# The last stage of a graph and mixer block: which engine scales, normalises and adds the residual

## The chip, the core and the metric

The kernel runs on one core of a Trainium2 chip. The metric is the time of one execution on the device in microseconds (us). Of the kernel before, three executions are shown: 1532.58, 1532.64 and 1529.76 us, with a median of 1532.58. The profile is of one further execution, which took 1528.06 us, with a span of 1526.5 us from the first instruction to the last.

## The reference

`x` has 1250 rows of 1024 values. Cut to what matters here:

```python
xn = layernorm(x)
gnn:  h = sigmoid(xn @ wenc.T + benc); hout = segment_sum((h @ conv)[src] * w, dst) + h @ lin.T
      p = hout @ wdec.T + bdec
mix:  o = num / den                                  # linear attention over Q, K, V of xn
      a = layernorm(o) * ga + ba
      m = a + gelu(a @ W1 + b1) @ W2 + b2 + xn
x2 = x + p + m
out = x2 + ffn(layernorm(x2))                        # 8 experts, 256 tokens each, chosen by a router
```

For each tile of rows the last stage before the router thus needs the residual `x + xn + bdec + b2 + a`. Since `xn` is `(x - mean) * rstd`, the first part is `x * (1 + rstd) - mean * rstd`, one scaling of x by two values of each row.

## The kernel before

The 1250 rows are ten tiles of 128 (the last has 98). Five products with 1024x1024 matrices come first, each over all ten tiles, with the edge sums of the graph part between them. The stage that the change touches is the loop over the ten tiles that follows (`final_turns`, which calls a `fin_step(t, u)` of each engine; t is the tile, u = t % 2). The router and the experts come after it.

There is no planner: each engine has its own list of instructions in an order written by hand, and waits on semaphores. In a tile of the last stage:

- TensorE (`fin_step` from L2239): the product with W1 (24 matmuls, values split into a high and a low half, `s3_ready`), the attention product of the next tile (`attention`, L2203, `s1_ready`), four transposes of the Gelu (L2255, `s4_ready`), the product with wdec (24 matmuls), the transposes of the tile before's `xf` (L2225, `s6_ready`), the product with W2 (24 matmuls), inside which, after three quarters, the transposes of the next tile's `at` stand (`turn_a`, L2218, `s2_ready`). When W2 is done, `fin_ready` is raised. The logits of the tile before follow (L2235, `s7_ready`).
- VectorE (`fin_step` from L1343): adds the MLP's bias (L1346), divides the next tile's attention and takes its layer norm (`attention_norm`, L1286), writes the low half of the Gelu (L1349, placed inside it) and of `at` (`a_low`, L1328), adds the residual to the accumulated product (L1361, which makes x2 in `z0`), reads the logits of the tile before (L1372), and takes the layer norm of x2 into `xf` (L1368).
- ScalarE (`fin_step` from L1832): the Gelu (L1834), its high half (L1837), the copy of the turned `xf` (L1846), the high half of the turned `at` (`a_high`, L1830).
- GpSimd (`fin_step` from L729): waits for `fin_ready` of the tile before, splits the graph part's tile into halves (L733, L735), and then works on the residual in the tile `rest` (the buffer `wraw`, two halves in turn): copies the tile's two scalars (L741), scales x (L743), adds the row of biases `bsum` (L746), and adds the activation `at` (L749, `rest_ready`).
- SyncE issues the loads and stores: the graph part of the next tile, `pq` for the attention, the store of x2, the load of x two tiles ahead, the store of `xf`, in this order.

`z0` holds first the divided attention and then x2; `tp` in PSUM holds first the turned `xf` and then the turned `at`.

A layer norm's statistics are `layer_norm_stats` (L828): two `bn_stats` over 512 values each, `bn_aggr`, four small instructions that make a first guess of the inverse root, and three Newton steps of two instructions each on 128x1 columns (L850 and L852), with a wait on `ln_step` ahead of each. A layer norm takes 11 counts of `ln_step`; `ln_of(t, n)` says how many layer norms precede the one named.

Of the kernel before, what the change touches and what calls it, by code (L numbers as in the profile page):

```python
# [9 lines left out]
ALU = mybir.AluOpType  # L10
# [3 lines left out]
P = 128  # L14
ds = bass.ds


def build(nc, x, src, dst, edge_weight, wenc, benc, wdec, bdec, conv_w, lin_w,
# [42 lines left out]
    with ExitStack() as ctx:  # L61
# [250 lines left out]
        LN_STEPS = 11  # L312
# [8 lines left out]
        LN0 = T  # L321
# [76 lines left out]
        def wait_alone(e, s, value):  # L398


            e.wait_ge(s, value)
            e.sem_inc(wait_passed, 1)

# [244 lines left out]
        def _(pool):  # L648
# [80 lines left out]
            def fin_step(t, u):  # L729
# [80 lines left out]
        def _(dve):  # L810
# [17 lines left out]
            def layer_norm_stats(z, l):  # L828
# [4 lines left out]
                n = LN_STEPS * l  # L833
# [12 lines left out]
                for k in range(3):  # L846
                    r, t = nw[:, 3 + 2 * k:4 + 2 * k], nw[:, 4 + 2 * k:5 + 2 * k]
                    to = rstd[:, :] if k == 2 else nw[:, 5 + 2 * k:6 + 2 * k]
                    dve.wait_ge(ln_step, n + 5 + 2 * k)
                    dve.scalar_tensor_tensor(t, r, nw[:, 1:2], r, ALU.mult, ALU.mult).then_inc(ln_step, 1)  # L850
                    dve.wait_ge(ln_step, n + 6 + 2 * k)
                    dve.scalar_tensor_tensor(to, t, 1.5, r, ALU.add, ALU.mult).then_inc(ln_step, 1)  # L852
                dve.wait_ge(ln_step, n + LN_STEPS)

            def norm_x(t):
                u = t % 2
                dve.wait_ge(raw_loaded[u], 16 * (t // 2 + 1))
                layer_norm_stats(raw[:, u, :], t)
# [427 lines left out]
            def attention_norm(t, between=None):  # L1286
# [22 lines left out]
                layer_norm_stats(z0, ln_of(t, 0))  # L1309
# [10 lines left out]
            def ln_of(t, n):  # L1320

                if n == 0:
                    return LN0 if isinstance(t, int) and t == 0 else 2 * t + (LN0 - 1)
# [1088 lines left out]
```

## Time and profile before

| | us |
|---|---|
| median of the runs shown (lowest, highest) | 1532.58 (1529.76, 1532.64) |
| the profiled execution | 1528.06 |
| its span | 1526.5 |
| TensorE busy in the span | 1339.5 (88%) |
| VectorE busy | 894.6 (59%) |
| ScalarE busy | 585.6 (38%) |
| GpSimd busy | 505.5 (33%) |
| the ten tiles, from the first L1361 to the last | 1001.55 to 1232.80 |

Busy time is a mean over stages of different kinds, so it doesn't say what a stage waits for. The views used below are the busy time by stretch, the waits (who waited for whom), the timeline (instructions in order of time, with the idle time ahead of them in brackets), the chain of waits that ended last, and the groups by line. PE is TensorE's matmuls, PEld its weight loads, DVE is VectorE, ACT is ScalarE, POOL is GpSimd. The names of buffers are those of the program's tensors: `za` holds `z0` and `at`, `zn` holds `bsum` and `xf`, `wraw` holds `rest`.

### The profile page before, as it was taken

How to read it: one execution, taken by the hardware profiler on the slowest of the kernel's cores; microseconds unless marked ns; L12 is line 12 of the kernel's file. 1: busy time of each engine (PE TensorE's matmuls, PEld its weight loads, DVE VectorE, ACT ScalarE, POOL GpSimd, SP SyncE). 2: the span in 40 equal slices, each digit the busy share in tenths (PEclk: the TensorE clock that was granted, in tenths of full speed). 3: DMA queues.
4: the chain of work that ended last, by engine and by line, in shares of the span. 5: the costliest groups of instructions: out<-in, count | busy, mean ns of one | idle time of the engine just before them, and what ended most of it. 6: DMA issues, size and time to landing. Idle time of an engine off the chain costs nothing.

```text
span 1526.5 us, 18840 instructions
## 1 busy us (share of the span) xinstructions
PE 1339.5 (88%) x6831; PEld 1136.0 (74%) x6831; DVE 894.6 (59%) x1734; ACT 585.6 (38%) x877; POOL 505.5 (33%) x375
## 2 busy tenths in 40 slices
PE   3699999999999999999899973588989854999996
PEld 3588777778888888888678862477777654898995
DVE  4466478766666435645144544577676746666762
ACT  2233255555655545545243431011111120555562
POOL 0000165645654656665233310233232400112111
PEclk9799999999999999999999995699999965899999
DMA  4443467777777666876365334223232122678894
GB/s 157 135 151 148 137 212 197 190 233 219 231 216 235 177 191 183 265 200 160 92 207 165 114 105 116 69 76 107 65 112 73 72 80 97 214 223 252 262 253 79
DMA packets 85115, 246.93 MB, mean 162 GB/s; under 512 B 16294, under 2 KB 31432, under 8 KB 85034
## 3 DMA queue, kind: packets, MB, share of 16 engines
q1 hardware_dynamic: 46736, 139.86, 27.8%
q0 software_dynamic: 20624, 69.53, 19.1%
q10 hardware_dynamic: 17674, 36.48, 6.4%
q8 instruction: 48, 0.79, 0.2%
q14 instruction: 33, 0.27, 0.1%
HBM read 181.90 MB, written 63.93 MB: 161 GB/s over the span
## 4 chain that ended last, share of the span: by engine, by line
PE 65%; DVE 14%; issue 9%; DMA 7%; ACT 4%; POOL 1%; ACTq 0%; POOLq 0%; DVEq 0%; SPq 0%
PE acc L2163 8%; PE acc L2164 8%; PE acc L2166 8%; DVE nw L850 3%; PE acc L2342 2%; PE acc L2343 2%; PE acc L2344 2%; PE mB L2057 2%; PE mB L2058 2%; DMA kv_sb<-in_L_gnn_wenc_dram 1%; PE tp L2044 1%; PE acc L2265 1%; PE acc L2266 1%; PE acc L2267 1%; DMA kv_sb<-in_L_gnn_lin_weight_dram 1%
## 5 line engine op out<-in xcount | busy, mean ns | idle before, releaser
L2163 PE MATMUL acc<-W,xh_all 128*128 128x512 f32 x800 | 320.6, 401 | 1.1 <-POOL xl_all L662 1.1
L2164 PE MATMUL acc<-W,xh_all 128*128 128x512 f32 x800 | 313.2, 392 | 0.0
L2166 PE MATMUL acc<-W,xl_all 128*128 128x512 f32 x800 | 247.9, 391 | 0.0
L673 POOL DMA_INDIRECT W<-h_d,edge_cols x170 | 168.7, 992 | 173.7 <-PE mB L2058 130.5
L662 POOL TENSOR_TENSOR xl_all<-raw,xh_all 128x1024 fp32r<-128x1024 f32 x50 | 120.2, 2404 | 301.3 <-ACT xh_all L1670 295.4
L1005 DVE SCALAR_TENSOR_TENSOR W<-W,edge_cols 128x500 fp32r<-128x500 f32 x170 | 114.4, 736 | 115.9 <-ACT W L1737 115.7
L2163 PEld LDWEIGHTS acc<-W,xh_all 128*128 128x128 f32 x800 | 151.2, 189 | 32.0 <-POOL xl_all L662 1.6
L2166 PEld LDWEIGHTS acc<-W,xl_all 128*128 128x128 f32 x800 | 150.7, 188 | 32.4
L2164 PEld LDWEIGHTS acc<-W,xh_all 128*128 128x128 f32 x800 | 151.4, 189 | 29.8 <-issue 0.5
L1737 ACT ACTIVATE W<-W,edge_cols 128x500 fp32r<-128x500 f32 x170 | 106.5, 703 | 107.3 <-PE mB L2058 102.9
L920 DVE TENSOR_TENSOR W<-wraw,W 128x1024 fp32r<-128x1024 f32 x48 | 77.0, 1616 | 45.7 <-ACT W L1633 45.6
L1670 ACT CAST xh_all<-raw 128x1024 fp32r<-128x1024 f32 x50 | 52.6, 1052 | 107.6 <-PE acc L2166 100.7
L2342 PE MATMUL acc<-xh_all,W 128*128 128x256 f32 x256 | 76.0, 297 | 2.4 <-DVE xl_all L1503 2.4
L2343 PE MATMUL acc<-xh_all,W 128*128 128x256 f32 x256 | 75.3, 294 | 0.0
L2344 PE MATMUL acc<-xl_all,W 128*128 128x256 f32 x256 | 75.2, 294 | 0.0
L1079 DVE SCALAR_TENSOR_TENSOR za<-acc,bias 128x1024 f32<-128x1024 f32 x30 | 36.7, 1223 | 55.4 <-PE acc L2166 55.3
L780 POOL DMA_INDIRECT raw<-xf_d,kv_sb x16 | 15.8, 985 | 159.5 <-PE tp L2332 86.2
L1633 ACT CAST W<-wraw 128x1024 fp32r<-128x1024 f32 x48 | 49.5, 1044 | 41.4 <-DMA wraw<-in_L_mix_Wfq_dram 7.5
L683 POOL DMA_INDIRECT hout_d<-kv_sb,row_i x34 | 62.0, 1824 | 5.7 <-issue 5.7
L733 POOL CAST xh_all<-ot 125x512 fp32r<-125x512 f32 x10 | 6.1, 611 | 171.8 <-PE acc L2282 163.1
L791 POOL DMA_INDIRECT out_dram<-ot,kv_sb x16 | 25.4, 1586 | 100.9 <-DMA out_dram<-ot,kv_sb 72.5
L850 DVE SCALAR_TENSOR_TENSOR nw<-nw 128x1 f32<-128x1 f32 x90 | 54.3, 603 | 3.2
(401 smaller groups left out, 3043.2 us busy)
## 6 DMA issues: line engine op xcount, KB each, us to landing
wraw<-in_L_ffn_w_dram SPq DMA_DIRECT2D x32, 512.0 KB
raw<-xT_d SPq DMA_DIRECT2D x30, 512.0 KB, 3.6
za<-in_L_ffn_w_dram SPq DMA_DIRECT2D x16, 512.0 KB
zn<-in_L_ffn_w_dram SPq DMA_DIRECT2D x16, 512.0 KB
xT_d<-ot ACTq DMA_DIRECT2D x10, 512.0 KB, 2.6
qT_d<-ot ACTq DMA_DIRECT2D x10, 512.0 KB, 5.1
kT_d<-ot ACTq DMA_DIRECT2D x10, 512.0 KB, 4.7
raw<-kT_d SPq DMA_DIRECT2D x10, 512.0 KB, 4.5
```

Source lines behind the costliest of these rows:

```text
L662: nc.gpsimd.tensor_tensor(xl[n % 2], raw[:, n % 2, :], xh[n % 2].bitcast(F32), ALU.subtract).then_inc(x_lo, 1)
L673: nc.gpsimd.indirect_dma_start(rows_at(v, k).bitcast(F32), None, h2_d[:, :], bass.IndirectOffsetOnAxis(ap=src_t[:, c:c + 1].bitcast(U32), ...
L850: dve.scalar_tensor_tensor(t, r, nw[:, 1:2], r, ALU.mult, ALU.mult).then_inc(ln_step, 1)
L920: dve.tensor_tensor(slot_lo(s), wraw[:, c % 2, :], slot_hi(s).bitcast(F32), ALU.subtract).then_inc(w_split, 1)
L1005: dve.scalar_tensor_tensor(rows_at(v, k), rows_at(v, k).bitcast(F32), w_t[:, c:c + 1], rows_hi_at(k).bitcast(F32), ALU.mult, ALU.subtract) ...
L1737: act.activation(rows_hi_at(k), rows_at(v, k).bitcast(F32), ACT.Copy, scale=w_t[:, c:c + 1]).then_inc(row_hi, 1)
L2163: pe.matmul(to, xh[u][:, xk], slot_hi(s, 512 * h, 512 * h + 512), start=k == 0, stop=False)
L2164: pe.matmul(to, xh[u][:, xk], slot_lo(s, 512 * h, 512 * h + 512), start=False, stop=False)
L2166: last = pe.matmul(to, xl[u][:, xk], slot_hi(s, 512 * h, 512 * h + 512), start=False, stop=k == KD - 1)
L2342: pe.matmul(to, slot_hi(s, w, w + P), xh_all[:, xk], start=k == 0, stop=False)
L2343: pe.matmul(to, slot_lo(s, w, w + P), xh_all[:, xk], start=False, stop=False)
L2344: last = pe.matmul(to, slot_hi(s, w, w + P), xl_all[:, xk], start=False, stop=k == KD - 1)
```

## The change

- Three instructions of 128x1024 become ScalarE activations (Identity with a scale and a bias from a column each): the scaling of x (was L743 on GpSimd), the application of the attention's layer norm (was L1314 on VectorE), and that of x2's (was L1368 on VectorE).
- The scaling of x for tile t+1 stands in ScalarE's step of tile t, behind `a_high(t+1)`; then follows the norm of x2. The application of the attention's norm of tile t+1 stands ahead of the copy of the turned `xf`.
- GpSimd keeps the split of the graph part and the addition of the bias row. Its copy of the two scalars, its scaling and its addition of `at` go.
- VectorE adds `at` to the residual, in `add_a(t+1)`, at the end of tile t, behind the norm statistics of x2 and the reading of the logits (which changes places with the statistics).
- In the layer norms of this stage a Newton step has three instructions: L850 is split into two `tensor_tensor`. A 15th count is for a new instruction that makes minus mean times rstd, the bias of the activation. The layer norms of x at the start keep their 11 steps.
- VectorE waits for `xf_ready` before it writes `z0` again.

```diff
-        LN_STEPS = 11
+        LN_STEPS, LN_TAIL = 11, 15
...
+        def ln_of(t, n):
+
+            if n == 0:
+                return LN_STEPS * T + LN_TAIL * (0 if isinstance(t, int) and t == 0 else 2 * t - 1)
+            return LN_STEPS * T + LN_TAIL * (2 * T - 1 if is_last(t, T) else 2 * t + 2)
...
                 nc.gpsimd.tensor_tensor(ol_, ho_raw, oh_.bitcast(F32), ALU.subtract).then_inc(ho_split, 1)
                 r = TAIL if is_last(t, T) else P
-                if isinstance(t, int):
-                    pool.wait_ge(x_loaded[u], 16 * (t // 2 + 1))
-                else:
-                    wait_alone(pool, x_loaded[u], 8 * t + (16 - 8 * u))
-                nc.gpsimd.tensor_copy(xs2[:, :], x_scale[:, ds(2 * t, 2)]).then_inc(xs_ready, 1)
                 wait_alone(pool, xs_ready, t + 1)
-                nc.gpsimd.tensor_scalar(rest[0:r, u, :], rest[0:r, u, :], xs2[0:r, 0:1], xs2[0:r, 1:2], ALU.mult,
-                                        ALU.add).then_inc(rest_step, 1)
-                pool.wait_ge(rest_step, 2 * t + 1)
                 nc.gpsimd.tensor_tensor(rest[0:r, u, :], rest[0:r, u, :], bsum[0:r], ALU.add).then_inc(rest_step, 1)
-                pool.wait_ge(rest_step, 2 * t + 2)
-                pool.wait_ge(a_ready, t + 1)
-                nc.gpsimd.tensor_tensor(rest[0:r, u, :], rest[0:r, u, :], at[0:r], ALU.add).then_inc(rest_ready, 1)
-
-            pool.wait_ge(x_scaled, 1)
+
...
+                    if steps == LN_STEPS:
+                        dve.wait_ge(ln_step, n + 5 + 2 * k)
+                        dve.scalar_tensor_tensor(t, r, nw[:, 1:2], r, ALU.mult, ALU.mult).then_inc(ln_step, 1)
+                        dve.wait_ge(ln_step, n + 6 + 2 * k)
+                    else:
+                        dve.wait_ge(ln_step, n + 5 + 3 * k)
+                        dve.tensor_tensor(t, r, r, ALU.mult).then_inc(ln_step, 1)
+                        dve.wait_ge(ln_step, n + 6 + 3 * k)
+                        dve.tensor_tensor(t, t, nw[:, 1:2], ALU.mult).then_inc(ln_step, 1)
+                        dve.wait_ge(ln_step, n + 7 + 3 * k)
                     dve.scalar_tensor_tensor(to, t, 1.5, r, ALU.add, ALU.mult).then_inc(ln_step, 1)
...
+                    dve.wait_ge(ln_step, n + steps - 1)
+                    dve.scalar_tensor_tensor(nw[:, 9:10], mv[:, 0:1], -1.0, rstd[:, 0:1], ALU.mult, ALU.mult).then_inc(
+                        ln_step, 1)
...
                     dve.wait_ge(x2_stored, 16 * t - 16)
+                    dve.wait_ge(xf_ready, t - 1)
...
-                unless_first(dve, t, s2_ready, t)
-                unless_first(dve, t, rest_ready, t)
-                dve.tensor_scalar(at, z0, mv[:, 0:1], rstd[:, 0:1], ALU.subtract, ALU.mult).then_inc(a_norm, 1)
...
+            def add_a(t, u):
+                r = TAIL if is_last(t, T) else P
+                dve.wait_ge(rest_step, t + 1)
+                dve.wait_ge(a_ready, t + 1)
+                dve.tensor_tensor(rest[0:r, u, :], rest[0:r, u, :], at[0:r], ALU.add).then_inc(rest_ready, 1)
...
                 dve.tensor_tensor(z0, acc[1][:, :], rest[:, u, :], ALU.add).then_inc(x2_ready, 1)
+                dve.wait_ge(x2_ready, t + 1)
+                layer_norm_stats(z0, ln_of(t, 1), LN_TAIL)
                 if not (isinstance(t, int) and t == 0):
                     read_logits(t - 1)
-                dve.wait_ge(x2_ready, t + 1)
-                layer_norm_stats(z0, ln_of(t, 1))
-                unless_first(dve, t, s6_ready, t)
-                unless_first(dve, t, xf_stored, 16 * t)
-                dve.tensor_scalar(xf, z0, mv[:, 0:1], rstd[:, 0:1], ALU.subtract, ALU.mult).then_inc(xf_ready, 1)
+                if not is_last(t, T):
+                    add_a(t + 1, 1 - u)
...
             a_low(0)
-            dve.wait_ge(bsum_ready, 1)
+            add_a(0, 0)
...
+            def scale_x(t, u):
+                r = TAIL if is_last(t, T) else P
+                if isinstance(t, int):
+                    act.wait_ge(x_loaded[u], 16 * (t // 2 + 1))
+                else:
+                    wait_alone(act, x_loaded[u], 8 * t + (16 - 8 * u))
+                act.activation(rest[0:r, u, :], rest[0:r, u, :], ACT.Identity, bias=x_scale[0:r, ds(2 * t + 1, 1)],
+                               scale=x_scale[0:r, ds(2 * t, 1)]).then_inc(xs_ready, 1)
+
+            def apply_a(t):
+                wait_alone(act, ln_step, ln_of(t, 0) + LN_TAIL)
+                unless_first(act, t, s2_ready, t)
+                unless_first(act, t, rest_ready, t)
+                act.activation(at, z0, ACT.Identity, bias=nw[:, 9:10], scale=rstd[:, 0:1]).then_inc(a_norm, 1)
+
+            def apply_xf(t):
+                wait_alone(act, ln_step, ln_of(t, 1) + LN_TAIL)
+                unless_first(act, t, s6_ready, t)
+                unless_first(act, t, xf_stored, 16 * t)
+                act.activation(xf, z0, ACT.Identity, bias=nw[:, 9:10], scale=rstd[:, 0:1]).then_inc(xf_ready, 1)
+
...
                 act.copy(hh_all[:, :], mB[:, :]).then_inc(g_hi, 1)
+                if not is_last(t, T):
+                    apply_a(t + 1)
                 if not (isinstance(t, int) and t == 0):
                     turned_xf(t - 1)
                 if not is_last(t, T):
                     a_high(t + 1)
+                    scale_x(t + 1, 1 - u)
+                apply_xf(t)
...
+            act.wait_ge(x_scaled, 1)
+            apply_a(0)
             a_high(0)
+            scale_x(0, 0)
             final_turns(act, fin_step)
```

## Rows read from the trace of the kernel before

**Rows 1.** Busy us by stretch: bounds, length, PE, PEld, DVE, ACT, POOL, granted clock, DMA

```profile
core 0 of [0], span 1526.5 us
...
1053.10:1078.00 24.90, 22.52 (x126) 19.19 (x126) 19.35 (x43) 3.25 (x4) 7.98 (x6) 1.00 0.29 95
1078.00:1104.70 26.70, 24.22 (x127) 20.45 (x126) 19.44 (x44) 3.24 (x4) 8.00 (x7) 0.94 0.28 88
...
1001.50:1232.80 231.30, 206.83 (x1080) 174.52 (x1080) 166.35 (x370) 28.20 (x35) 72.67 (x59) 0.96 0.25 83
```

**Rows 2.** The waits between 975 and 1232 us: in total us, times, longest us

```profile
PE mB L2255 <- ACT ot L1834: 24.2, 9, 4.2
```

**Rows 3.** The timeline of one tile, VectorE, GpSimd and TensorE (start us, us)

```profile
1053.12 1.21 DVE L1361 TENSOR_TENSOR za<-acc,wraw 128x1024 f32<-128x1024 f32 x1
1053.17 1.28 POOL L735 TENSOR_TENSOR xl_all<-ot,xh_all 125x512 fp32r<-125x512 f32 x1
...
1054.37 1.29 DVE L831 BATCH_NORM_STATS2 bn<-za 128x6 f32<-128x512 f32 x2
...
1056.08 2.40 POOL L746 TENSOR_TENSOR wraw<-wraw,zn 128x1024 f32<-128x1024 f32 x1
...
1056.68 1.80 DVE L850 SCALAR_TENSOR_TENSOR nw<-nw 128x1 f32<-128x1 f32 x1
...
1058.55 2.37 POOL L749 TENSOR_TENSOR wraw<-wraw,za 128x1024 f32<-128x1024 f32 x1
1058.72 2.22 DVE L850 SCALAR_TENSOR_TENSOR nw<-nw 128x1 f32<-128x1 f32 x1
...
1062.35 0.68 DVE L1346 TENSOR_TENSOR ot<-mB,edge_cols 128x512 f32<-128x512 f32 x1
...
1063.75 0.66 PE L2255 MATMUL mB<-ident,ot 128*128 128x128 f32 x4 [2.38 <-ACT ot L1834]
```

**Rows 4.** The chain of waits, from that tile into the next (start us, us)

```profile
1074.95 0.89 PE tp L2218 x8
...
1078.05 0.97 DVE za L1361
```

**Rows 5.** The timeline of VectorE at the last tile, with GpSimd idle

```profile
1232.80 1.22 DVE L1361 TENSOR_TENSOR za<-acc,wraw 128x1024 f32<-128x1024 f32 x1 [10.94 <-PE acc L2282]
...
1234.51 1.28 DVE L831 BATCH_NORM_STATS2 bn<-za 128x6 f32<-128x512 f32 x2
...
1236.81 0.22 DVE L850 SCALAR_TENSOR_TENSOR nw<-nw 128x1 f32<-128x1 f32 x1
1237.06 0.16 DVE L852 SCALAR_TENSOR_TENSOR nw<-nw 128x1 f32<-128x1 f32 x1
...
1238.15 0.81 DVE L1368 TENSOR_SCALAR zn<-za,mv,rstd 128x1024 f32<-128x1024 f32 x1
```

**Rows 6.** L920 of VectorE: durations ns min/median/max over the execution

```profile
L920 DVE TENSOR_TENSOR W<-wraw,W x48: 1211/1225/3698, 79.3 to 912.5; 128x1024 fp32r<-128x1024 f32 x48
```

**Rows 7.** Groups of ScalarE's instructions over the whole execution (busy us, mean ns)

```profile
L1670 ACT CAST xh_all<-raw 128x1024 fp32r<-128x1024 f32 x50 | 52.6, 1052 | 107.6 <-PE acc L2166 100.7 <-DVE ot L1132 2.9 <-DVE kv_sb L915 1.8
...
L1799 ACT ACTIVATE ot<-zn,ones 128x1024 f32<-128x1024 f32 x10 | 11.5, 1151 | 0.2
...
L1689 ACT ACT_TABLE_LOAD x1 | 1.3, 1283 | 0.0
```

**Rows 8.** The timeline at the first two tiles, VectorE, then TensorE

```profile
966.35 0.25 DVE L850 SCALAR_TENSOR_TENSOR nw<-nw 128x1 f32<-128x1 f32 x1
...
974.18 1.94 PE L2218 MATMUL tp<-ident,za 128*128 128x128 f32 x8 [12.29 <-DVE za L1318]
...
988.38 0.23 DVE L1290 TENSOR_SCALAR rden<-acc 128x6 f32<-128x6 f32 x2 [1.03 <-PE mA L2203]
...
996.75 1.22 DVE L1318 TENSOR_TENSOR za<-za,bias 128x1024 f32<-128x1024 f32 x1
...
998.28 1.04 PE L2218 MATMUL tp<-ident,za 128*128 128x128 f32 x8
```

More of the change, by code:

```diff
@@ L320, in build @@
         TANHS = ("FK", "FQ")
-        LN0 = T
         HT = T // 2
@@ L826, in then, with layer_norm_stats @@
                 dve.wait_ge(dve_chain, n_chain[0])
-            def layer_norm_stats(z, l):
+            def layer_norm_stats(z, n, steps=LN_STEPS):
                 for h in range(2):
@@ L848, in layer_norm_stats @@
                     to = rstd[:, :] if k == 2 else nw[:, 5 + 2 * k:6 + 2 * k]
-                    dve.wait_ge(ln_step, n + 5 + 2 * k)
-                    dve.scalar_tensor_tensor(t, r, nw[:, 1:2], r, ALU.mult, ALU.mult).then_inc(ln_step, 1)
-                    dve.wait_ge(ln_step, n + 6 + 2 * k)
-                    dve.scalar_tensor_tensor(to, t, 1.5, r, ALU.add, ALU.mult).then_inc(ln_step, 1)
-                dve.wait_ge(ln_step, n + LN_STEPS)
+                    if steps == LN_STEPS:
[8 more added lines that the diff above has]
+                        dve.wait_ge(ln_step, n + 7 + 3 * k)
+                    dve.scalar_tensor_tensor(to, t, 1.5, r, ALU.add, ALU.mult).then_inc(ln_step, 1)
+                if steps == LN_STEPS:
+                    dve.wait_ge(ln_step, n + LN_STEPS)
+                else:
+                    dve.wait_ge(ln_step, n + steps - 1)
+                    dve.scalar_tensor_tensor(nw[:, 9:10], mv[:, 0:1], -1.0, rstd[:, 0:1], ALU.mult, ALU.mult).then_inc(
+                        ln_step, 1)
             def norm_x(t):
@@ L857, in norm_x @@
                 dve.wait_ge(raw_loaded[u], 16 * (t // 2 + 1))
-                layer_norm_stats(raw[:, u, :], t)
+                layer_norm_stats(raw[:, u, :], LN_STEPS * t)
                 dve.tensor_copy(xstat[:, 2 * t:2 * t + 1], mv[:, 0:1])
@@ L1308, in attention_norm @@
                     between()
-                layer_norm_stats(z0, ln_of(t, 0))
+                layer_norm_stats(z0, ln_of(t, 0), LN_TAIL)
                 if isinstance(t, int) and t == 0:
                     dve.wait_ge(ba_b1_loaded, 32)
-                unless_first(dve, t, s2_ready, t)
-                unless_first(dve, t, rest_ready, t)
-                dve.tensor_scalar(at, z0, mv[:, 0:1], rstd[:, 0:1], ALU.subtract, ALU.mult).then_inc(a_norm, 1)
                 dve.wait_ge(a_norm, t + 1)
@@ L1318, in attention_norm @@
                 dve.tensor_tensor(at, at, bias[:, 1, :], ALU.add).then_inc(a_ready, 1)
-            def ln_of(t, n):
-                if n == 0:
-                    return LN0 if isinstance(t, int) and t == 0 else 2 * t + (LN0 - 1)
-                return (LN0 + 2 * T - 1) if is_last(t, T) else 2 * t + (LN0 + 2)
             def a_low(t):
@@ L1360, in fin_step @@
                     dve.wait_ge(x2_stored, 16 * T - 16)
+                    dve.wait_ge(xf_ready, T - 1)
                 dve.tensor_tensor(z0, acc[1][:, :], rest[:, u, :], ALU.add).then_inc(x2_ready, 1)
+                dve.wait_ge(x2_ready, t + 1)
+                layer_norm_stats(z0, ln_of(t, 1), LN_TAIL)
                 if not (isinstance(t, int) and t == 0):
                     read_logits(t - 1)
-                dve.wait_ge(x2_ready, t + 1)
-                layer_norm_stats(z0, ln_of(t, 1))
-                unless_first(dve, t, s6_ready, t)
-                unless_first(dve, t, xf_stored, 16 * t)
-                dve.tensor_scalar(xf, z0, mv[:, 0:1], rstd[:, 0:1], ALU.subtract, ALU.mult).then_inc(xf_ready, 1)
+                if not is_last(t, T):
+                    add_a(t + 1, 1 - u)
             def read_logits(t):
@@ L1830, in a_high @@
                 act.copy(ah, tp[:, :]).then_inc(a_hi, 1)
+            def scale_x(t, u):
+                r = TAIL if is_last(t, T) else P
+                if isinstance(t, int):
+                    act.wait_ge(x_loaded[u], 16 * (t // 2 + 1))
+                else:
+                    wait_alone(act, x_loaded[u], 8 * t + (16 - 8 * u))
[11 more added lines that the diff above has]
+                act.activation(xf, z0, ACT.Identity, bias=nw[:, 9:10], scale=rstd[:, 0:1]).then_inc(xf_ready, 1)
             def fin_step(t, u):
```

1 line of the change is left out of this document (removed).

## The prediction

> **What bounds the kernel now.** I read the page first: TensorE is busy for most of the span, so a change on VectorE, ScalarE and GpSimd pays only where TensorE waits for them. The diff touches one stage, the ten tiles between about 955 and 1239 us. The busy time by stretch shows how that stage runs [rows 1]: from one addition of L1361 to the next it takes 24.9 to 25.1 us at a granted clock of 1.00 in four full tiles, and 26.5 to 26.7 us at 0.94 in four others; with the last one (25.0 us at 0.93) nine intervals make 231.3 us. VectorE has 19.4 us of work in each, ScalarE 3.3 us, GpSimd 8.0 us, so none is full; TensorE has 22.5 us in a fast one.
>
> The view of waits gives TensorE's largest gap a name [rows 2]: nine times the transposes of the Gelu (L2255) wait for ScalarE, 24.2 us in all, 4.2 us of them in the last tile, where no attention product fills the gap. The timeline says why [rows 3]. Two small instructions on a 128x1 column (L850) take 1.80 and 2.22 us, each just until a GpSimd addition ends (L746 at 1058.48, L749 at 1060.92). The same instruction takes 0.22 us when GpSimd is idle [rows 5]. VectorE is therefore late for the MLP bias (L1346 at 1062.35), the Gelu follows, and TensorE stands for 2.38 us. From L2255 to the next L1361 it is then TensorE, the copy and the split, 1078.05 - 1063.75 = 14.30 us [rows 3, 4]. So the tile's cycle is 10.63 us from L1361 to L2255 (1063.75 - 1053.12), mostly VectorE, plus 14.30 us, mostly TensorE.
>
> **The change, part by part: the 10.63 us.** New path from the start of L1361 to L2255:
> - to the start of the statistics 1.25, and from there to the first small instruction of the Newton steps 2.31 [rows 3]. The reading of the logits moves behind the statistics.
> - GpSimd. Its copy of two scalars, its scaling and its last addition are gone. Its bias addition, 2.40 us, has its input already, since ScalarE scaled x during TensorE's last products of the tile, and so starts behind L735, at about 54.5, and ends at 56.9. The first small product starts at 56.68: 0.22 us of stall, where there were 3.6 us (1.80 + 2.22 less twice 0.22).
> - Each Newton step was two instructions, 0.45 us: 1.34 us for three, 1236.81 to 1238.15 [rows 5]. It becomes three without a pointer operand; L852, such a one, starts nothing else for 0.20 us (1237.06, 0.16 long, and the 0.04 that I read between it and its follower). Three times 0.60 is 1.80.
> - the new instruction for minus mean times rstd is of L850's form: 0.25. The logits: 0.20, an estimate from the same small forms.
> - the addition of the activation to the residual, now on VectorE with both inputs in SBUF: the form of L920, 1.225 us at its median [rows 6], 1.26 with the gap. GpSimd is idle by then.
> - L1346 to L2255 as now, 1.40 [rows 3]. L1368 (0.81) leaves VectorE. ScalarE does it beside the addition, and must be ready for the Gelu: its start is at 1.25+2.31+0.22+1.80+0.25+0.05 = 5.88, its end at 7.13, and the Gelu is wanted at about 8.0. Hidden; cover lost, it costs what it is late.
> Sum: 1.25+2.31+0.22+1.80+0.25+0.20+1.26+1.40 = 8.69, which is 1.94 less. The cycle is 8.69 + 14.30 = 22.99 us; TensorE's own floor is 1078.05 - 1053.12 - 2.38 = 22.55, so 0.44 us of gap are left.
>
> **The price of the new ScalarE instructions.** A cast of 128x1024 from SBUF takes 1.05, an Identity with one pointer operand 1.15 [rows 7]; the new three have two pointers, so by the same step 1.25 (bounds 1.15 and 1.35). The attention norm is applied so too. Its path to turn_a grows by 0.45 (Newton) + 0.25 (minus mean) + 1.25 + 0.05 - 0.84 (L1314, a twin of L1368, with its gap) = 1.16 us. Behind that waiting instruction stand, on ScalarE, the copy of the transposed xf, a_high and the scaling of x; each is wanted later, or is on the same path anyway. In the second tile VectorE runs freely now: L1290 at 988.38, last addition over at 997.97, turn_a at 998.28 [rows 8]. With 1.16 more it is over at 999.13, 10.75 us behind L1290. In the later tiles of the new kernel L1290 starts 0.4 us before L2255 (at TensorE's last attention product), and turn_a comes 11.20 behind L2255 (1074.95 - 1063.75 [rows 3, 4]): ready at 10.4, 0.8 us to spare. In the first cycle, which has no transpose of xf, it is 0.9 us too late, and that is paid.
>
> The second wait that is added, VectorE's for xf before z0 is written again, is met about 1.5 us before (7.13 against 8.4 and later). SP's store of xf comes 2 us sooner with it; its loads of the next tiles stand behind it, and are wanted most of a tile later.
>
> **Start and end.** First tile: L850 at 966.35, turn_a at 974.18 [rows 8]. GpSimd now has to wait for ScalarE's scaling, so that its scaling and bias addition no longer lie on the statistics: 966.46 (L735's form over) + 1.80 + 0.22 + 0.05 + 1.25 + 0.05 + 2.49 (two additions of 1.226) + 0.13 = 972.45: 1.7 us gained. After the last tile nothing hides xf: its end was 1238.96, 6.16 behind L1361 [rows 5]; it becomes 1.25+2.31+1.80+0.22+0.05+1.25 = 6.88, 0.7 us lost, as the statistics no longer wait for the logits but have 1.16 more to do.
>
> **The clock.** Four intervals took 1.6 to 1.7 us more, at 0.94 [rows 1]: 0.06 of 26.6 us is 1.6 us, and TensorE's busy time grows by the same (24.22 against 22.52), so the lower of the two levels was granted for a stretch of each. The gap at L2255 is the one place in a tile where TensorE stands still for long. With 0.44 us of it I expect no such stretch: 4 times 1.65 is 6.6. In the last tile the gap falls from 4.2 to about 2.3 us, between the two cases: half of 1.65, 0.8.
>
> **Sum:** -1.7 + 0.9 - 9 x 1.94 - 6.6 - 0.8 + 0.7 = -25.0 us. The profiled execution took 1528.06 us (span 1526.5 and 1.56 around it), which gives 1503.1; it is 4.5 below the median of the runs shown, 1532.58. The difference carries over: 1507.6 us as the next median, and 1507 because each of the handovers above is rounded up.
>
> **Two rules of the skill against this.** L920, all in SBUF, has a maximum of 3.70 against 1.225, one GpSimd addition more [rows 6]. The Trainium skill (SBUF — State Buffer, Who interferes with whom) says that any VectorE instruction with two SBUF inputs shares a read interface with GpSimd, and that the second to start blocks fully. By that rule the split into tensor_tensor is no escape, and is a loss of 0.45; the trace agrees in L920's maximum. If the split did escape, the cycle would be 0.22 shorter.
> L1799 (Identity) runs ten times between the Tanh passes, which have a single table load [rows 7]. The Trainium skill (ScalarE: Activation LUTs, Table sets: the hidden batching unit) says that cheap functions, identity among them, are in every set. Gelu beside Identity no row here shows, so a reload is a rival below.
>
> **Rivals.**
> - The clock stays as it is (18 in 100). For: the lower level also appears in half the tiles only, so its cause is not the gap alone. Against: both kinds of tile have the same gap, and it shrinks to a fifth. Then -25.0 + 7.4 = -17.6: 1515.
> - ScalarE reloads its table in each tile, 1.28 us (5 in 100). Before Gelu the load stands behind xf's end at 7.13: the Gelu starts at 8.41 instead of 8.0, 0.4 a tile, 3.6 in all; the one before the attention norm is hidden. 1511.
> - The gap closes fully, TensorE's floor (8 in 100): 9 x 0.44 = 4 less, 1503.5.
> - The handovers through ScalarE cost so much that turn_a is late by 1 us in every tile (4 in 100): 8 us back, 1515.
> - The other side: GpSimd's addition starts just ahead of the first small product and blocks it for all of its 2.4 us (4 in 100). The path becomes 8.69 + 2.2 = 10.9 against 10.63, 0.3 a tile more; the clock's loss stays; with 0.9 and 0.7 and without the gain at the start it is +4, 1537. It decides from 1.94 us of stall on. Against it: GpSimd starts by fin_ready and VectorE's path by the copy behind it, both tied to the same event, with 2.2 us between.
> - The change doesn't bite: L1346 waits for something that stood behind it, as the attention of TensorE or the store of x2, and the period stays within 0.2% (4 in 100). The waits [rows 2] name only ScalarE's Gelu.
>
> **How the numbers follow.** The forecast has 57 in 100, with 1502 to 1512 for the unknown prices (ScalarE 0.1, the small instructions 0.05 each, clock of the last tile). The range takes in the floor, the reload and the clock's rival, each with some 2.5 us for the level of the runs: 1500 to 1518. A difference under 0.2%, 3 us, can't be told from none. Faster 92, same 4, slower 4.
>
> **What would show it.** L850's successors at 0.15 to 0.25 us, at most one stall, of some 0.2 us, per tile; L2255's wait at about 0.5 us in eight tiles; intervals of 23.0 us at clock 1.00; turn_a without a wait from the third tile on; no second table load for Gelu. The prediction is wrong if intervals stay above 24 us, or if TensorE's wait moves to turn_a.

## The result, and the profile after

The changed kernel takes 1497.34 us at the median of four executions (1496.62 to 1498.50); the kernel before took 1532.07 us beside it (1529.76 to 1532.64). The ratio is 0.9777, with a 95% interval of 0.976 to 0.9794: 34.7 us less. The sign and the waits that would go were forecast, but the size was not: 25 us were expected for 34.7, and 1507 us, with a range that ended at 1500, for 1497.34. The kernel is 9.7 us faster than forecast. The traced execution took 1497.37 us with a span of 1495.8, 30.7 us less than the one before.

Where the 30.7 us went is read off four marks in the two traces: the first attention product, the first and the last residual addition (L1361, now L1364), and the end of the span.

| stretch (us) | before | after | difference | forecast |
|---|---|---|---|---|
| up to the first attention product | 958.1 | 959.5 | +1.4 | 0 |
| from there to the first residual addition | 43.5 | 42.9 | -0.6 | -1.7 + 0.9 = -0.8 |
| nine intervals to the last residual addition | 231.3 | 201.3 | -30.0 | -24.9 |
| from there to the end | 293.7 | 292.2 | -1.5 | +0.7 |

Only the third row is clear of scatter: the other stretches differ by as much or more between traces of one kernel (last table of the next section).

The busy time by stretch, of two intervals and of all nine (bounds, length, then PE, PEld, DVE, ACT, POOL busy, the granted clock, the DMA share and GB/s):

```profile
1024.50:1047.10 22.60, 22.57 (x127) 19.13 (x126) 16.42 (x50) 6.75 (x8) 4.25 (x4) 1.00 0.32 105
...
1047.10:1069.70 22.60, 22.60 (x127) 19.15 (x126) 16.45 (x50) 6.78 (x8) 4.25 (x4) 1.00 0.32 104
...
1002.30:1203.60 201.30, 199.10 (x1080) 168.19 (x1080) 140.09 (x430) 57.54 (x61) 38.95 (x31) 1.00 0.28 96
```

These answer to [rows 1]: 22.6 us for 24.9 or 26.7, the granted clock 1.00 throughout, ScalarE with 6.8 us of work a tile for 3.3, GpSimd 4.3 for 8.0. The last interval, with no attention product in it, took 20.88 us for 24.96.

The timeline of one tile, all engines in order of time (start us, us), answers to [rows 3, 4]:

```profile
1023.28 1.24 ACT L1840 ACTIVATE wraw<-wraw,x_scale 128x1024 f32<-128x1024 f32 x1
...
1024.56 1.22 DVE L1364 TENSOR_TENSOR za<-acc,wraw 128x1024 f32<-128x1024 f32 x1
...
1025.83 2.40 POOL L743 TENSOR_TENSOR wraw<-wraw,zn 128x1024 f32<-128x1024 f32 x1
...
1028.12 0.16 DVE L847 TENSOR_TENSOR nw<-nw 128x1 f32<-128x1 f32 x1
...
1028.31 0.16 DVE L849 TENSOR_TENSOR nw<-nw 128x1 f32<-128x1 f32 x1
...
1029.86 0.16 DVE L856 SCALAR_TENSOR_TENSOR nw<-mv,rstd 128x1 f32<-128x1 f32 x1
...
1029.98 0.17 DVE L1374 TENSOR_TENSOR score<-mA,rb_row 128x8 f32 x1
...
1030.09 1.23 DVE L1343 TENSOR_TENSOR wraw<-wraw,za 128x1024 f32<-128x1024 f32 x1
...
1030.22 1.24 ACT L1853 ACTIVATE zn<-za,nw,rstd 128x1024 f32<-128x1024 f32 x1 [5.70 <-DVE nw L856]
...
1031.23 0.68 DVE L1348 TENSOR_TENSOR ot<-mB,edge_cols 128x512 f32<-128x512 f32 x1
...
1031.95 0.63 ACT L1857 ACTIVATE ot<-ot 128x512 f32<-128x512 f32 x1 [0.48 <-DVE ot L1348]
...
1032.64 0.64 PE L2285 MATMUL mB<-ident,ot 128*128 128x128 f32 x4
...
1032.84 0.23 DVE L1294 TENSOR_SCALAR rden<-acc 128x6 f32<-128x6 f32 x2 [0.93 <-PE mA L2233]
...
1040.03 1.25 ACT L1847 ACTIVATE za<-za,nw,rstd 128x1024 f32<-128x1024 f32 x1 [6.12 <-DVE nw L856]
...
1042.57 1.22 DVE L1320 TENSOR_TENSOR za<-za,bias 128x1024 f32<-128x1024 f32 x1
...
1043.44 0.39 PE L2312 MATMUL acc<-W,hw_all 128*128 128x512 f32 x1
...
1043.85 1.09 PE L2248 MATMUL tp<-ident,za 128*128 128x128 f32 x8
```

Three things are to be seen here. First, GpSimd's one addition (L743) runs from 1025.83 to 1028.23, and the first small product (L847) starts at 1028.12 and takes 0.16 us like all others: no stall is left where there were 1.80 and 2.22 us [rows 3]. ScalarE scales x (L1840) ahead of that, and applies the norm of x2 (L1853) beside VectorE's addition L1343. Second, the Gelu (L1857) starts at 1031.95 and L2285 follows the attention product with no idle time in brackets: it starts 8.08 us behind L1364 (1032.64 - 1024.56), where it was 10.63. Third, at the bottom, VectorE's last addition for `at` (L1320) ends at 1043.79, after TensorE's last product had started at 1043.44, and the transposes L2248 start at 1043.85. The margin there is gone, as the waits of the stage show (in total us, times, longest us):

```profile
PE tp L2248 <- DVE za L1320: 11.3, 2, 10.5
...
PEld tp L2248 <- DVE za L1320: 4.2, 8, 1.2
...
PE mB L2285 <- ACT ot L1857: 1.7, 1, 1.7
```

TensorE's weight loads for L2248 wait in eight places; 1.2 us is the longest, the second tile's. The one wait of L2285 that is left, 1.7 us, is in the last tile, where it was 4.2 [rows 2].

### The profile page after: what moved, and what is told of

Read it like the earlier page. It is cut to its first block, busy times and chain, and to the rows that moved or that the text cites. A ratio compares the mean times of both kernels' runs of the same rounds, so it can differ in the third digit from the quotient of the medians.

```text
span 1495.8 us, 18980 instructions
## 1 busy us (share of the span) xinstructions
PE 1332.4 (89%) x6831; PEld 1129.6 (76%) x6831; DVE 865.3 (58%) x1804; ACT 621.2 (42%) x907; POOL 467.8 (31%) x345
## 4 chain that ended last, share of the span: by engine, by line
PE 71%; DVE 10%; issue 7%; DMA 6%; ACT 3%; POOL 1%; ACTq 0%; POOLq 0%; SPq 0%; DVEq 0%
PE acc L2193 9%; PE acc L2194 9%; PE acc L2196 9%; PE acc L2372 2%; PE acc L2373 2%; PE mB L2088 2%; PE acc L2374 2%; PE mB L2087 2%; PE tp L2074 2%; DMA kv_sb<-in_L_gnn_wenc_dram 2%; DMA kv_sb<-in_L_gnn_lin_weight_dram 1%; PE mB L2276 1%; PE mB L2278 1%; PE mB L2277 1%; PE tp L2362 1%
## 5 line engine op out<-in xcount | busy, mean ns | idle before, releaser
L784 POOL DMA_INDIRECT out_dram<-ot,kv_sb x16 | 26.3, 1643 | 98.7 <-DMA out_dram<-ot,kv_sb 68.1
L2372 PEld LDWEIGHTS acc<-xh_all,W 128*128 128x128 f32 x256 | 50.9, 199 | 3.1 <-DVE xl_all L1505 2.8
```

The lines of the kernel that those rows point to most:

```text
L2372: pe.matmul(to, slot_hi(s, w, w + P), xh_all[:, xk], start=k == 0, stop=False)
```

## The experiments

Each was run beside the kernel before on the same chip; "before" is its median there.

**The kernel before, again (e1, and later e13 to e15).**

> The kernel before, unchanged, for a second profile and for the level of its runs. Open is why the median fell by 34.7 us while the two profiled executions differ by 30.7 (1528.06 and 1497.37). Theory A: the number of tiles in which the lower clock is granted varies from execution to execution; then this profile shows another number of 26.6 us intervals than the first one's four, and its time differs from 1528 by about 1.65 us for each. Theory B: the count is always four and the 4 us lie elsewhere, in the stages ahead of or behind the ten tiles.

Measured: 1531.14 us for 1531.99; the traced execution 1527.87, again with four intervals at 0.94, in other tiles than the first trace's. So far neither theory was told apart; the runs at the end of this section do that.

**The split alone (e2).** The kernel before with:

```diff
-                    dve.scalar_tensor_tensor(t, r, nw[:, 1:2], r, ALU.mult, ALU.mult).then_inc(ln_step, 1)
...
+                        dve.tensor_tensor(t, r, r, ALU.mult).then_inc(ln_step, 1)
+                        dve.wait_ge(ln_step, n + 6 + 3 * k)
+                        dve.tensor_tensor(t, t, nw[:, 1:2], ALU.mult).then_inc(ln_step, 1)
```

> The kernel before with nothing but the split of the Newton product into two tensor_tensor (LN_TAIL 14). Theory A (an instruction with two SBUF inputs waits for GpSimd whatever its kind): the chain still stands until GpSimd's last addition is over, and then has six instructions left where it had three, so L2255 comes 0.5 to 0.6 us later in each tile: 1535 to 1539 us. Theory B (the split escapes the wait): 3.6 us off VectorE's path in each tile, TensorE's gap of 2.4 us goes, and the kernel is at about 1503 to 1508 us.

Measured: 1541.86 us for 1531.99, ratio 1.006 (1.0034 to 1.0085). The timeline of VectorE and GpSimd in one tile of it:

```profile
1061.67 2.40 POOL L746 TENSOR_TENSOR wraw<-wraw,zn 128x1024 f32<-128x1024 f32 x1
...
1062.29 1.80 DVE L854 TENSOR_TENSOR nw<-nw 128x1 f32<-128x1 f32 x1
...
1064.12 0.16 DVE L856 TENSOR_TENSOR nw<-nw 128x1 f32<-128x1 f32 x1
...
1064.14 2.38 POOL L749 TENSOR_TENSOR wraw<-wraw,za 128x1024 f32<-128x1024 f32 x1
...
1064.31 2.23 DVE L858 SCALAR_TENSOR_TENSOR nw<-nw 128x1 f32<-128x1 f32 x1
...
1066.57 0.16 DVE L854 TENSOR_TENSOR nw<-nw 128x1 f32<-128x1 f32 x1
```

The small `tensor_tensor` (L854) stands 1.80 us, until L746 is over at 1064.07, just as L850 did; then a `scalar_tensor_tensor` without a pointer operand (L858) stands 2.23 us for L749. Theory B falls: the kind of the small instruction does not matter. The Trainium skill (SBUF — State Buffer, Who interferes with whom) says that a VectorE instruction with two SBUF inputs contends with a GpSimd instruction that reads SBUF; the trace agrees, with 1.80 and 2.23 us. The time lies above theory A's 1535 to 1539. The fast intervals grew from 24.9 to 25.4, the 0.5 us expected; but seven of the first eight were now at 0.94, not four or five, which is the rest of the 10 us.

**GpSimd's last addition alone moved to VectorE (e3).** The kernel before with `add_a` (the change's own, without the rest of it) behind `xf`:

```diff
-                nc.gpsimd.tensor_tensor(rest[0:r, u, :], rest[0:r, u, :], at[0:r], ALU.add).then_inc(rest_ready, 1)
...
                 dve.tensor_scalar(xf, z0, mv[:, 0:1], rstd[:, 0:1], ALU.subtract, ALU.mult).then_inc(xf_ready, 1)
+                if not is_last(t, T):
+                    add_a(t + 1, 1 - u)
```

> The kernel before with GpSimd's last addition alone moved to VectorE, at the tile's end behind xf; GpSimd keeps the copy, the scaling and the bias row, VectorE keeps both norms, Newton steps as before. Theory A (port waits): the first product still waits for the bias addition (1.8 us), the second takes 0.22 instead of 2.22, and the addition costs 1.2: L2255's path 10.63 - 2.0 + 1.2 = 9.8, 0.8 us less a tile, gap 1.6 us: 7 us less, 1525, and down to 1518 if the smaller gap also takes away the low clock. Theory B (the move to ScalarE is what counts, not GpSimd): no change, 1532.

Measured: 1518.85 us for 1531.99, ratio 0.9905 (0.9873 to 0.9938), 13.1 us less. Its trace:

```profile
1060.77 2.40 POOL L746 TENSOR_TENSOR wraw<-wraw,zn 128x1024 f32<-128x1024 f32 x1
...
1061.38 1.80 DVE L847 SCALAR_TENSOR_TENSOR nw<-nw 128x1 f32<-128x1 f32 x1
...
1063.41 0.22 DVE L847 SCALAR_TENSOR_TENSOR nw<-nw 128x1 f32<-128x1 f32 x1
...
1065.04 1.22 DVE L1344 TENSOR_TENSOR wraw<-wraw,za 128x1024 f32<-128x1024 f32 x1
...
1066.18 0.68 DVE L1349 TENSOR_TENSOR ot<-mB,edge_cols 128x512 f32<-128x512 f32 x1
```

The first small product (L847) still stands for the bias row, the second takes 0.22. Intervals are 24.05 to 24.14, 0.8 less than a fast one of before, and all nine are at clock 1.00: the gaps at the Gelu's transposes, 1.5 to 2.0 us in the first eight intervals, bring no low clock, nor does the last one's, of 3.35 us. The time is theory A's, at the lower end of its range.

**The changed kernel without the split (e4):**

```diff
-        LN_STEPS, LN_TAIL = 11, 15
+        LN_STEPS, LN_TAIL = 11, 12
...
-                    if steps == LN_STEPS:
+                    if True:
                         dve.wait_ge(ln_step, n + 5 + 2 * k)
                         dve.scalar_tensor_tensor(t, r, nw[:, 1:2], r, ALU.mult, ALU.mult).then_inc(ln_step, 1)
```

> The changed kernel without the split: Newton steps of two instructions with the pointer operand (LN_TAIL 12). Theory A: no port wait is left either way, as GpSimd's bias addition ends just when the first product starts; VectorE's path is 0.4 us shorter per norm but TensorE sets the period of 22.6 us: the same as the changed kernel within 1 us, 1496 to 1498. Theory B (the split is needed): the first product waits up to 2.4 us and L2255 shows a gap of up to 0.2 us or more per tile: above 1499.

Measured: 1495.43 us for 1531.99, ratio 0.9774 (0.9738 to 0.981). The times do not tell it from the changed kernel, but the traces do: its intervals are 22.3 us, 0.3 shorter, and the weight loads of L2248 waited 0.3 us in all between 1010 and 1190 us, for 3.1 us with the split. The split's cost lies where `turn_a` waits for the attention norm, which the prediction had given 0.8 us to spare. Theory A with a wrong period; in the intervals the split is a loss of 0.3 us each.

**A gap made on purpose (e5, e6).** The changed kernel with one or two additions on VectorE into a buffer that nothing reads, ahead of the MLP bias (in e6 the second waits for the first). The edit of e5:

```diff
             def fin_step(t, u):
+                dve.tensor_tensor(raw[:, 1, :], bias[:, 0, :], bias[:, 1, :], ALU.add)
                 dve.wait_ge(s3_ready, t + 1)
```

> The changed kernel with one addition of 128x1024 (1.2 us, into a buffer that nothing reads) on VectorE ahead of the MLP bias in each tile. It makes a gap on TensorE of about 1.2 us where there is none now. Theory A (the low clock follows the gap, whatever makes it): 9 times 1.2 is 10.8 us, plus 1.65 us for each tile in which the low clock comes, some but under half of them: 1508 to 1514. Theory B (the low clock comes from something else in the kernel before): 1508, no interval with a granted clock under 1.00.

> As the kernel with one such addition, but with two in each tile (2.5 us): a gap on TensorE of about 2.4 us, that of the kernel before. Theory A (the low clock follows the gap): 9 times 2.4 is 21.6, plus four or more times 1.65: 1525 to 1530, intervals of 25.1 at clock 1.00 and of 26.7 at 0.94. Theory B: 1519, all intervals 25.1 at 1.00.

Measured: 1510.69 and 1530.01 us, for 1530.45. The busy time by stretch, two intervals of e5:

```profile
1072.07:1095.69 23.62, 22.54 (x126) 19.21 (x125) 17.51 (x51) 6.76 (x7) 4.25 (x3) 1.00 0.31 100
...
1095.69:1119.21 23.52, 22.55 (x126) 19.22 (x125) 17.49 (x52) 6.76 (x7) 4.25 (x3) 1.00 0.30 100
```

and two of e6:

```profile
1079.16:1103.98 24.82, 22.55 (x126) 19.22 (x125) 18.73 (x53) 6.75 (x7) 4.25 (x3) 1.00 0.28 95
...
1103.98:1130.39 26.41, 24.17 (x126) 20.36 (x125) 18.71 (x52) 6.88 (x7) 4.25 (x3) 0.94 0.27 89
```

With one addition the waits of L2286, the Gelu's transposes, sum to 11.7 us (2.9 of them in the last tile), the intervals are 23.4 to 23.9 (mostly 23.5 to 23.6) and the first eight are at 1.00. With two the waits sum to 22.7 us (4.1 in the last), and four of the first eight intervals are at 0.94 and 26.3 to 26.4 us long, the others 24.8 to 25.1: the pattern of the kernel before [rows 1], and its time too (ratio 0.9991, 0.9979 to 1.0003).

In e6 GpSimd does as little as in the changed kernel. So TensorE's longer gap brings the low clock, whatever makes it. Of the first eight intervals of a traced execution none was low with gaps of 1.0 to 1.3 us (e5) and 1.5 to 2.0 us (e3), four or five with 2.2 to 2.9 us (before, e6), seven with 2.9 to 3.4 us (e2). The length of one gap does not settle it alone: gaps of the same length went either way before, and in the last interval 3.35 us in e3 brought no low clock while 1.86 us in e8 (below) did. What else decides is open. In e5 no interval but the last shows it, so theory A's surcharge for it was wrong there.

**More work on GpSimd (e7, e8).** The changed kernel with, behind the bias row, one of:

```diff
+                nc.gpsimd.tensor_tensor(raw[:, 1, :], bias[:, 0, :], bias[:, 1, :], ALU.add)
...
+                nc.gpsimd.memset(raw[:, 1, :], 0.0)
```

> The changed kernel with a second addition of 128x1024 on GpSimd (two inputs read from SBUF, 2.4 us, into a buffer that nothing reads) behind the bias row. It runs from about 3.7 to 6.1 us behind the residual addition, beside the Newton steps, in which all instructions have two SBUF inputs. Theory A (such an instruction waits until GpSimd's is over): one small tensor_tensor per tile of about 2.3 us, L2255 late by 2.3, gap 2.3: 9 times 2.3 is 21, and the clock's loss as in the kernel before: 1518 to 1528. Theory B (the split keeps the chain clear of GpSimd): 1497, as the changed kernel.

> The same place on GpSimd, but a memset of 128x1024, which reads nothing from SBUF. Theory A1 (only GpSimd's reads are in the way): no small instruction longer than 0.25 us, 1497. Theory A2 (any GpSimd instruction is in the way): one of them lasts as long as the memset, and L2255 is late by that.

Measured: 1520.92 and 1503.08 us, for 1530.45. e7's timeline:

```profile
1060.13 0.16 DVE L848 TENSOR_TENSOR nw<-nw 128x1 f32<-128x1 f32 x1
...
1060.19 2.40 POOL L744 TENSOR_TENSOR raw<-bias 128x1024 f32<-128x1024 f32 x1
...
1060.32 2.29 DVE L850 TENSOR_TENSOR nw<-nw 128x1 f32<-128x1 f32 x1
...
1064.44 1.58 PE L2234 MATMUL acc<-kv_sb,raw 128*128 128x130 f32 x12 [1.42 <-DVE score L1375]
```

and e8's:

```profile
1052.67 0.16 DVE L848 TENSOR_TENSOR nw<-nw 128x1 f32<-128x1 f32 x1
...
1052.71 0.96 POOL L744 MEMSET raw<- 128x1024 f32 x1
...
1052.86 0.16 DVE L850 TENSOR_TENSOR nw<-nw 128x1 f32<-128x1 f32 x1
```

The split product (L850) waits 2.29 us for an addition, nine times in nine tiles. Beside the memset (0.96 us) it takes 0.16 us. On the stall theories A and A1 hold: what GpSimd reads is in the way, not what it writes. But the rest of theory A for e7 came out otherwise, though its range was met. From the second interval to the eighth TensorE stands 1.42 us at the attention product (L2234), which waits for the reading of the logits (L1375), and 0.31 us at the Gelu's transposes, where 2.3 us were expected; these seven intervals are 24.5 us at clock 1.00. Only the first (26.0 us at 0.93, gap 2.3 us) and the last (25.4 us at 0.87) show the low clock. e8's first eight intervals are 22.2 to 22.6, as the changed kernel's. Its time is 6 us above the 1497 of theory A1. Of the 5.6 us between its traced execution and the changed kernel's 1.7 are in the last interval:

```profile
1184.65:1207.26 22.61, 20.75 (x96) 16.91 (x95) 8.81 (x38) 3.47 (x4) 5.87 (x8) 0.92 0.12 47
```

The changed kernel's took 20.88 at 1.00 with a gap of 1.73 us in place of 1.86. Another 2.3 lie ahead of the first attention product and 1.5 behind the last addition, which is scatter: both stretches vary as much between traces of the unchanged kernel (last table of this section).

**The addition back on GpSimd (e10)**, beside the changed kernel again (e9). The edit of e10:

```diff
                 nc.gpsimd.tensor_tensor(rest[0:r, u, :], rest[0:r, u, :], bsum[0:r], ALU.add).then_inc(rest_step, 1)
...
+                nc.gpsimd.tensor_tensor(rest[0:r, u, :], rest[0:r, u, :], at[0:r], ALU.add).then_inc(rest_ready, 1)
...
-                if not is_last(t, T):
-                    add_a(t + 1, 1 - u)
```

> The changed kernel, unchanged, beside the three others of this call. Nine intervals of 22.6 us or less at clock 1.00, 1496 to 1499 us, and a spread of its runs of 2 us where the kernel before, with its gap in every tile, spreads over 10.

> The changed kernel with the addition of the activation put back on GpSimd, behind its bias row; scaling and both norms stay on ScalarE, the split stays. Theory A (port): GpSimd's second addition runs from 3.7 to 6.1 us behind the residual addition and holds one small tensor_tensor for 2.3 us, as the second addition without a reader did; VectorE is rid of its 1.14 us: path 8.08 + 2.1 - 1.14 = 9.0, a gap of about 1 us and intervals of 23.5 at clock 1.00: 1504 to 1508. Theory B (it matters little who adds): 1497.

Measured: e9 1499.14 us (1498.71 to 1500.90), e10 1515.64 us, for 1532.58. Both theories for e10 were too low. Its timeline:

```profile
1052.49 2.40 POOL L746 TENSOR_TENSOR wraw<-wraw,za 128x1024 f32<-128x1024 f32 x1
...
1052.50 2.40 DVE L852 TENSOR_TENSOR nw<-nw 128x1 f32<-128x1 f32 x1
...
1054.79 0.39 PE L2279 MATMUL mB<-W,xl_all 128*128 128x512 f32 x1
...
1056.42 0.17 DVE L1375 TENSOR_TENSOR score<-mA,rb_row 128x8 f32 x1
...
1056.73 1.58 PE L2234 MATMUL acc<-kv_sb,raw 128*128 128x130 f32 x12 [1.55 <-DVE score L1375]
```

The stall is the one expected (L852, 2.40 us). But from the second interval to the eighth TensorE does not stand at the Gelu's transposes: as in e7, it stands 1.55 us at the attention product (L2234), whose release is the reading of the logits (L1375). The change put that reading behind the norm's statistics, and `attention` waits for it, since the logits lie in the PSUM tile `mA`, which it writes. The product with W1 had ended; the attention, 2 us of work that used to lie under VectorE's path, now comes after it. So the intervals are 24.4 and not 23.5. In the changed kernel the logits are read at 1029.98 and the attention product comes at 1030.86: it costs nothing there, but only by 0.7 us.

**Both norms back on VectorE (e11)**, with the 11 steps of before:

```diff
+                dve.tensor_scalar(at, z0, mv[:, 0:1], rstd[:, 0:1], ALU.subtract, ALU.mult).then_inc(a_norm, 1)
...
+                dve.tensor_scalar(xf, z0, mv[:, 0:1], rstd[:, 0:1], ALU.subtract, ALU.mult).then_inc(xf_ready, 1)
...
-                    apply_a(t + 1)
...
-                apply_xf(t)
```

> The changed kernel with both norms applied by VectorE again and 11 steps in each (no split, no minus mean); the scaling stays on ScalarE, the bias row on GpSimd, the addition of the activation on VectorE. Theory A (GpSimd's relief brings the gain, the norms' move little): path 1.25 + 2.31 + 1.34 + 0.84 + 0.05 + 1.14 + 1.41 = 8.34, a gap of 0.2 to 0.4 us, and no wait at the second tile: 1495 to 1500. Theory B (the norms' move is a main part): above 1505.

Measured: 1497.29 us for 1532.58, ratio 0.9769 (0.9743 to 0.9796), beside 0.9779 (0.9757 to 0.9802) of the changed kernel on the same chip. Theory A: ScalarE's taking of the two norms, with the split and the 15th step that go with it, brings nothing. In the traces e11's nine intervals take 201.7 us, the changed kernel's 201.3 and e4's, with the norms on ScalarE and no split, 198.7: the move of the norms takes some 3 us off the intervals, and the split gives them back. With e3 this divides the gain roughly: GpSimd's last addition to VectorE is 13 us, and the rest, some 21 us, is a difference between runs: its copy and scaling to ScalarE together with the logits' new place, which no run separates.

**A faster one (e12).** Without the split; where nothing hides ScalarE's 1.25 us the norm is applied by VectorE, and the last tile's addition stands behind the Gelu's low half:

```diff
+                if isinstance(t, int) and t < 2:
+                    dve.wait_ge(ln_step, ln_of(t, 0) + LN_TAIL)
...
+                    dve.tensor_scalar(at, z0, mv[:, 0:1], rstd[:, 0:1], ALU.subtract, ALU.mult).then_inc(a_norm, 1)
...
                     gelu_low()
+                    add_a(t, u)
                     route_constants()
...
+                if is_last(t, T):
...
+                    dve.tensor_scalar(xf, z0, mv[:, 0:1], rstd[:, 0:1], ALU.subtract, ALU.mult).then_inc(xf_ready, 1)
```

> An attempt at a faster one: the changed kernel without the split, with VectorE applying the norm where nothing hides it (attention's in the first two tiles, x2's in the last), and the addition of the activation in the last tile behind the Gelu's low half rather than ahead of the MLP bias. By the terms: 0.5 at the first tile, 0.4 at the second (TensorE's wait for turn_a), 1.1 of the last tile's gap of 1.4 to 1.7, 0.5 behind the last tile; the missing split is worth what the kernel without it showed, 1.5 to 2. Together 3 to 4 us below the changed kernel: 1493 to 1495. If the last stages are bound otherwise: 1495 to 1497.

Measured: 1491.97 us (1491.08 to 1493.12) for 1532.58, ratio 0.9732 (0.971 to 0.9755); 7.2 us below e9 on the same chip, more than expected. In the traces: 1.6 less between the first attention product and the first residual addition (40.6 for 42.2), 2.6 less in the nine intervals (198.6 for 201.2), and 2.1 less behind them, of which 1.0 is `xf`; 1.4 more lie ahead of the stage, where nothing was changed. The 2.6 us in the intervals are the missing split, as in e4 (198.7). The last tile's gap is still 1.4 us: the addition was not what made it (e4 has 1.4 too), and that part of the attempt gave nothing.

**What the forecast left open: the level (e13 to e16).**

> The kernel before, unchanged, for one more traced execution. Theory A: the 4 us by which its median stands above its two traced executions (1528.06, 1527.87, both with four intervals of 26.6 us) are intervals at the lower clock, so an execution of 1531 us or more shows five to eight of them. Theory B: they lie in the stages ahead of the ten tiles, which took 958.1 to 966.0 us in the fourteen traces so far with the same instructions; then an execution of 1531 us or more shows four such intervals and a longer stretch ahead.

> As the run before it: a further traced execution of the kernel before. Theory A: its time above 1528 is 1.65 us for each interval at the lower clock above four. Theory B: it is in the stretch ahead of the first attention product.

> As the two runs before it. With three more executions the count of intervals at the lower clock and the stretch ahead can each be set beside the execution's time.

> The changed kernel, unchanged, for a third traced execution on the chip of the three of the kernel before. Nine intervals at clock 1.00 summing to 201 us under both theories; under theory B its stretch ahead varies as that of the kernel before does, by some us.

| traced execution | us | ahead | nine intervals | at the low clock, of the first eight | behind |
|---|---|---|---|---|---|
| before, first | 1528.06 | 958.1 | 231.3 | 4 | 293.7 |
| before, e1 | 1527.87 | 960.4 | 231.2 | 4 | 291.0 |
| before, e13 | 1530.31 | 957.8 | 233.6 | 5 | 294.3 |
| before, e14 | 1532.86 | 960.7 | 233.5 | 5 | 294.4 |
| before, e15 | 1535.18 | 963.1 | 233.7 | 5 | 294.0 |
| changed, first | 1497.37 | 959.5 | 201.3 | 0 | 292.2 |
| changed, e9 | 1499.66 | 959.6 | 201.2 | 0 | 295.0 |
| changed, e16 | 1502.20 | 962.2 | 201.3 | 0 | 295.1 |

Two of e15's intervals, by busy time:

```profile
1083.94:1108.96 25.02, 22.55 (x126) 19.21 (x125) 19.37 (x43) 3.25 (x4) 8.00 (x6) 1.00 0.29 94
...
1108.96:1135.49 26.53, 24.15 (x126) 20.36 (x125) 19.37 (x43) 3.25 (x4) 7.99 (x6) 0.94 0.27 89
```

Both theories hold a part. An execution of the kernel before has four or five low intervals (and a last one at 0.93 or 0.87), 231.2 or 233.6 us in the nine; the changed kernel's nine come to 201.2 or 201.3 in each of three traces. The stretch ahead, where the instructions are the same, varies by 5.3 us in the kernel before and by 2.7 in the changed one, and the one behind by 3.4 and 2.9. The first trace of before, on which the sum was made, was of the lower kind in both respects. Against an execution with five the change takes 32.4 us off the nine intervals.

## Why the prediction was wrong, point by point

Right were the wait that bound each tile (VectorE's two stalled products behind GpSimd's additions), that both would go, that the chain would then cost TensorE little, and that the low clock of the first eight intervals would go with the gap. ScalarE's new instructions take 1.24 us for my 1.25, and 6.88 us from the last residual addition to the end of `xf` were forecast and measured. The first stretch, -0.8, was -0.6.

Wrong was one wait, at `turn_a`, and the rest are terms of the sum, all mis-sized to one side. The sum gave 25.0 us and the two traces differ by 30.7: of the 5.7 us, 5.1 are in the nine intervals, 2.2 behind them, and 1.6 go the other way ahead of them. The last two figures lie within scatter. The other 4.5 us are the level that was added to the sum (1507.6 before it was rounded to 1507).

- **The 8.69 us from L1361 to L2255 were 8.08.** The stall I had left in the sum, 0.22, was zero: GpSimd's addition ended 3.67 us behind L1364 for my 3.78, and the product, which started 0.11 us before that end, was not held. A Newton step of three takes 0.58 and not 0.60 (0.06 for three), the step for minus mean 0.12 and not 0.25, reading the logits 0.11 and not 0.20; L1343 keeps VectorE for 1.14 of its 1.23 us, as the next one starts under its end, where I took 1.26. The sum is 0.61. TensorE is not ready before that, so the gap of 0.44 us is gone: the rival "TensorE's floor", given 8 in 100, is what happened. 8 x 0.4 is 3.2 us. That rival alone would have given 1503.5, still 6 us too much.
- **The margin of 0.8 us at `turn_a` does not exist.** The prediction named a wait there as a sign of being wrong, and expected none from the third tile on. I let L1290 start 0.4 us before L2255. It starts 0.2 behind it (1032.84 and 1032.64), since the attention product's end, for which it waits, lies behind the next matmul's start; the trace of before had the same 0.2 in its second tile, 988.38 [rows 8]. The path behind it took 10.95 us and not 10.75, as z0's first instruction (L1305) waited another 0.2. TensorE's loads thus wait 0.4 us a tile (3.1 us in seven places between 1010 and 1190): the wait left at TensorE did move there. This cost 0.3 us in each interval, as e4's 22.3 shows, and so TensorE's floor is 22.3 and not 22.55. It worked against the first miss.
- **The last tile.** Its gap fell to 1.7 us and not to 2.3, and no low clock came with it: 20.88 us, where my terms give 22.2. I took half of 1.65 us for the clock, a choice between two cases; the whole of it went.
- **The level.** I carried the 4.5 us between the traced execution and the median over to the new kernel. They were partly low intervals: the forecast took back four, and three of five traces have five, with a last interval at 0.87 too (2.4 us in sum). These can't carry over to a kernel whose nine intervals are all at clock 1.00. The remaining 1.6 us by which the medians differ more than the traces lie within the scatter of the unchanged stretches.

The new place of the logits' reading was taken as harmless, with no rival for it. It is, by 0.7 us; e7 and e10 show it as the first thing that breaks when the chain is held.

The range erred with these: its lower end left 3.5 us for "TensorE's floor" and nothing for the level of the runs beyond that.

## What to carry to other kernels

When a small instruction lasts exactly until another engine's one ends, look for that other engine's work and move it, not the small instruction: splitting it made this kernel 0.6% slower, taking 2.4 us from GpSimd made it 1% faster. Price TensorE's gaps by what the clock adds as well, and expect that part to vary from one execution to the next; a traced execution can be one with fewer slow stretches than most. When a chain is shortened until TensorE sets the period, the next wait is the one with the least margin, so measure margins from the end of what an instruction waits for and not from the start of what follows it.

## What the runs showed of the hardware

- VectorE's 128x1 `tensor_tensor` and `scalar_tensor_tensor`, with or without a pointer operand, waited 1.8 to 2.4 us for a GpSimd `tensor_tensor` when started beside it (e2, e3, e7, e10), and not for its memset of 0.96 us (e8). Those that started 0.10 to 0.14 us before the end of GpSimd's addition took their usual 0.16 us (after, e9, e16; 0.22 with a pointer operand in e4, e11, e12).
- TensorE's lower level came more often with longer gaps: in none of the first eight intervals at 1.0 to 1.3 us (e5) or 1.5 to 2.0 us (e3), in four or five at 2.2 to 2.9 us (before, e6), in seven at 2.9 to 3.4 us (e2). Each low interval was 1.5 to 1.7 us longer, with the same instructions. Single gaps did not follow the order (3.35 us in e3's last interval without it, 1.86 us in e8's with it).
- An Identity of 128x1024 with scale and bias from columns took 1.24 us on ScalarE beside 1.15 with one pointer operand [rows 7], and stood beside Gelu in every tile with one table load in the stage (1.28 us, at 977.92).
